# A Mamba layer's run-in: convolutions by tap sums, SiLU in one pass, softplus spread over three engines, the C copy moved by one place

### What does this kernel compute?

```python
xn = x / sqrt(mean(x * x) + 1e-6) * norm_w
x_proj, z = split(xn @ W_in)
xc = silu(causal_depthwise_conv(x_proj, conv_w, 4 taps) + conv_b)
dt_raw, Bp, Cp = split(xc @ W_x)              # 1, 16 and 16 columns
dt = softplus(dt_raw * w_dt + b_dt)
A_bar = exp(dt * -exp(A_log));  Bx = dt * Bp * xc
h = A_bar[t] * h + Bx[t];  y[t] = sum_n(h * Cp[t])   # 16 states
y = (y + xc * D_param) * silu(z)
out = y @ W_out + x
```

### What was edited?

In the first chunk three slices (0, 1 and 3) are convolved by VectorE taps, summed in `hc`; slice 2 stays on TensorE. VectorE interleaves the taps with the scaling of the projections. SiLU of the first chunk is one ScalarE activation (scale 2 on the half sums, and the full bias, a new column of `conv_h`, for slice 2). The squares of the two halves are added by VectorE ahead of the mean, which is then one product instead of two. The softplus argument of slice 0 comes from VectorE, those of slices 1 to 3 from GpSimd; before, all four came from ScalarE, whose own order of passes is changed as well. VectorE's two z copies move behind the first two scans. The C copy moves from slice 0 to slice 1, behind the decay. The second chunk's first slots move later.

```diff
-    SQ, MS, RSTD = -8, -7, (-6, 2)
-    XN_AT = 2
+    SQ, MS, RSTD = -8, -7, (-6, 5)
+    XN_AT = 6
-    XPROJ, XP = (2, 6, 10, 13), (7, 11, 15, 19)
+    XPROJ, XP = (5, 8, 11, 14), (8, 11, 15, 19)
-    FIRST_XP = {9: (0, 1), 10: (2,), 11: (3,)}
+    BY_TAPS = ((0, 1, 3), (0,))
-    EARLY = (2, 1)
...
# TensorE
-                        for k in range(KD):
+                        squares = range(KD) if j else (0,)
+                        for k in squares:
...
+                nc.tensor.matmul(ps_a[:, 1, :], one[32:33, :], rest[32:33, :], start=True, stop=True).then_inc(S["dtp_v"], 1)
+                c_row(0)
                 z(0, ZP[0])
-                c_row(0)
-                z(0, ZP[1])
                 b_row(0)
-                z(0, ZP[2])
-                z(0, ZP[3])
+                for c in range(1, CI):
+                    z(0, ZP[c])
...
# ScalarE
+                    if t in CV[j] and j == 0:
+                        c = CV[j].index(t)
+                        if c in BY_TAPS[0]:
+                            act.wait_ge(S["tap"], taps_done(0, c) + DCONV)
+                            nc.scalar.activation(xc[:, c, :], tap_sum(0, c), ACT.Silu, scale=2.0).then_inc(S["xc"], 1)
+                        else:
+                            act.wait_ge(S["conv"], conv_done(0, c))
+                            nc.scalar.activation(xc[:, c, :], fbank(0, c), ACT.Silu, scale=2.0,
+                                                 bias=conv_h[:, c, DCONV + 1:DCONV + 2]).then_inc(S["xc"], 1)
...
                 size(0)
-                value(0)
-                for c in range(CI):
-                    exponential(0, c)
-                    if c + 1 < CI:
-                        size(c + 1)
-                    if c == 0:
-                        c_row(0)
-                    if c >= 2:
-                        decay(0, c - 2)
-                    logarithm(0, c)
-                    if c + 1 < CI:
-                        value(c + 1)
+                exponential(0, 0)
+                logarithm(0, 0)
+                size(1)
+                c_row(0)
+                exponential(0, 1)
+                decay(0, 0)
+                logarithm(0, 1)
+                size(2)
+                exponential(0, 2)
+                logarithm(0, 2)
+                decay(0, 1)
+                size(3)
+                exponential(0, 3)
+                logarithm(0, 3)
...
                     for c in range(CI):
-                        if c == 0 and r:
-                            c_row(r)
                         if c >= (1 if r else 2):
                             decay(r, c)
                         if c == CI - 1 and r + 1 < ROWS:
                             decay(r + 1, 0)
                             b_row(r + 1)
+                        if c == 1 and r:
+                            c_row(r)
...
# GpSimd
                 normalised(0)
+                pool.wait_ge(S["value_0"], 1)
+                pool.wait_ge(S["row"], 1)
+                for c in range(1, CI):
+                    nc.gpsimd.tensor_scalar(uu[:, 0, c, :], dt_row, w_dt[:, c:c + 1], b_dt[:, c:c + 1],
+                                            ALU.mult, ALU.add).then_inc(S["v"], 4 if c == 1 else 2)
...
# VectorE
+                dve.wait_ge(S["sq"], 1)
+                nc.vector.tensor_tensor(sq[:, 0, :], sq[:, 0, :], sq[:, 1, :], ALU.add).then_inc(S["sum"], 1)
+                first_xp(0)
+                dve.wait_ge(S["pad"], 3)
+                tap_of(0, 0, 0)
+                tap_of(0, 0, 1)
+                first_xp(1)
+                tap_of(0, 0, 2)
+                first_xp(2)
+                tap_of(0, 0, 3)
+                tap_of(0, 1, 0)
+                first_xp(3)
+                for tap in range(1, DCONV):
+                    tap_of(0, 1, tap)
+                for tap in range(DCONV):
+                    tap_of(0, 3, tap)
                 for t in range(SQ, SLOTS):
                     front(0, t)
-                take_z(0)
-                take_z(1)
+                dve.wait_ge(S["dtp_v"], 1)
+                nc.vector.tensor_scalar(uu[:, 0, 0, :], ps_a[:, 1, :], w_dt[:, 0:1], b_dt[:, 0:1],
+                                        ALU.mult, ALU.add).then_inc(S["value_0"], 1)
+                nc.vector.tensor_copy(dt_row, ps_a[:, 1, :]).then_inc(S["row"], 1)
...
                         if r == 0 and c == 0:
                             step(0, 1)
+                        if r == 0 and c < 2:
+                            take_z(c)
```

More of the change, by code:

```diff
@@ L54 @@
 CI = DI // P
-PREPARED = 8
+PREPARED = 9
 DIAGONALS = CI * (DCONV + 1)
@@ L686, in prepare_mamba @@
     nc.gpsimd.tensor_copy(sel[:, :, :], row(sel32[:, :], P)).then_inc(step, 1)
+    nc.gpsimd.tensor_copy(conv_h[:, :, DCONV + 1], conv_b[:, :]).then_inc(step, 1)
     pool.wait_ge(step, 1)
@@ L769, in mamba @@
         ps_y = s.ps("ps_y", [P, CI, L])
-        names = "z_act u_pool b_in bx3 pad tap sq ms ln rstd xn xproj xp conv cv cth xc bc split dtp v abs exp soft dt u zp z_in zth z2 " \
+        names = "z_act u_pool b_in bx3 pad tap sq sum value_0 row dtp_v ms ln rstd xn xproj xp conv cv cth xc bc split dtp v abs exp soft dt u zp z_in zth z2 " \
                 "b_row c_row c_in ab bx scan kept hc hc_v y yz out x1"
@@ L774, in mamba @@
         hs = [hist[:, :, j * L:(j + 1) * L] for j in range(NCH)]
+        dt_row = hh[:, 1, 0, :]
         def fbank(j, c):
@@ L806, in bx_done, with taps_done, conv_done, tap_sum @@
             return CI + r
-        def on_pe(j, c):
-            return sum(CI - e for e in EARLY[:j]) + c + 1 - EARLY[j]
+        def taps_done(j, c):
+            return (len(BY_TAPS[0]) * j + BY_TAPS[j].index(c)) * DCONV
+        def conv_done(j, c):
+            return 1 + c if j else 1
+        def tap_sum(j, c):
+            return cv[:, c, :] if j else hc[:, c, :]
         with nc.Block() as block:
@@ L831, in front @@
                             pe.wait_ge(S["v"], v_done(j))
-                        for k in range(KD):
-                            last = nc.tensor.matmul(ps_f[:, :], mean[:, :], sq[:, k, :], start=k == 0, stop=k == KD - 1)
+                            pe.wait_ge(S["abs"], CI)
+                        else:
+                            pe.wait_ge(S["pad"], 3)
+                            pe.wait_ge(S["sum"], 1)
+                        squares = range(KD) if j else (0,)
+                        for k in squares:
+                            last = nc.tensor.matmul(ps_f[:, :], mean[:, :], sq[:, k, :], start=k == 0, stop=k == squares[-1])
                         last.then_inc(S["ms"], 1)
@@ L843, in front @@
                     for half in range(2):
-                        if t - 2 * half in CONV[j][EARLY[j]:]:
+                        if t - 2 * half in CONV[j] and CONV[j].index(t - 2 * half) not in BY_TAPS[j]:
                             c = CONV[j].index(t - 2 * half)
                             if half == 0:
-                                pe.wait_ge(S["xp"], j * CI + (CI if c else CI - 1))
-                                if c - (1 if j else 2) >= EARLY[j]:
-                                    pe.wait_ge(S["cth"], j * CI + c - (0 if j else 1))
+                                pe.wait_ge(S["xp"], j * CI + (CI if j else c + 1))
+                                if j and c > 1:
+                                    pe.wait_ge(S["cth"], c)
                             for tap in (2 * half, 2 * half + 1):
@@ L857, in front @@
                         if j and t == BC[j]:
-                            pe.wait_ge(S["cth"], (j + 1) * CI)
+                            pe.wait_ge(S["cth"], CI)
                         for c in (t - BC[j], t - BC[j] + 1):
@@ L948, in project_last @@
                                 last.then_inc(S["out"], 1)
-                pe.wait_ge(S["pad"], 3)
                 front(0, MS)
@@ L1010, in front @@
                         nc.scalar.activation(rstd[:, :], rstd[:, :], ACT.Exp, scale=-0.5).then_inc(S["rstd"], 1)
+                        if j == 0:
+                            act.preload_act_table_set("silu_and_others")
                     if t in XP and j:
@@ L1015, in front @@
                         nc.scalar.activation(xp[:, c, first:first + L], ps_f[:, :], ACT.Copy).then_inc(S["xp"], 1)
-                    if t in CV[j]:
+                    if t in CV[j] and j == 0:
[3 more added lines that the diff above has]
+                            nc.scalar.activation(xc[:, c, :], tap_sum(0, c), ACT.Silu, scale=2.0).then_inc(S["xc"], 1)
+                        else:
+                            act.wait_ge(S["conv"], conv_done(0, c))
+                            nc.scalar.activation(xc[:, c, :], fbank(0, c), ACT.Silu, scale=2.0,
+                                                 bias=conv_h[:, c, DCONV + 1:DCONV + 2]).then_inc(S["xc"], 1)
+                    if t in CV[j] and j:
                         c = CV[j].index(t)
@@ L1023, in front @@
                         half_b = conv_h[:, c, DCONV:DCONV + 1]
```

(37 more changed lines are left out.)

### What did one profiled run look like?

The page is one execution under the profiler, slowest core; times in us unless marked ns, Lnnn a source line. Parts: engine busy times, 40 slices in busy tenths (PEclk is TensorE's granted clock), DMA queues, the critical chain, the costliest instruction groups (busy, mean ns, idle before and its releaser), DMA issues. The chain is left out here.

```text
span 752.9 us, 16748 instructions; the slowest of 8 cores (748.6 to 752.9 us)
## 1 busy us (share of the span) xinstructions
PE 587.9 (78%) x6000; PEld 354.0 (47%) x6000; DVE 551.2 (73%) x1138; ACT 431.7 (57%) x1176; POOL 269.6 (36%) x287
## 2 busy tenths in 40 slices
PE   5968899999969887887666888878764785094998
PEld 2545578998854332332112433225343223073886
DVE  3975678888845788789889999998656294746633
ACT  2577777777753845555773556563537784524431
POOL 1300011111101197776876898883030000001432
PEclk9978799999979999998988999999885797586999
DMA  9220000000001000000000000000499300000000
GB/s 236 82 86 3 2 4 4 4 4 5 4 4 43 0 1 0 1 0 0 1 1 0 0 1 1 0 0 1 50 274 330 134 1 1 0 1 3 1 2 15
DMA packets 12922, 24.49 MB, mean 33 GB/s; under 512 B 3232, under 2 KB 7840, under 8 KB 12832
## 3 DMA queue, kind: packets, MB, share of 16 engines
q1 hardware_dynamic: 12832, 23.34, 11.0%
HBM read 23.07 MB, written 0.26 MB: 31 GB/s over the span
## 5 line engine op out<-in xcount | busy, mean ns | idle before, releaser
L1190 POOL TENSOR_TENSOR hc<-hh,cb 128x512 f32<-128x512 f32 x126 | 164.2, 1324 | 43.5 <-DVE hh L1336 40.2
L980 PE MATMUL ps_y<-hc,ident 128*128 128x512 f32 x256 | 139.2, 638 | 20.2 <-POOL hc L1190 18.0
L1095 ACT ACTIVATE ps_a<-dt,a_neg 128x512 f32<-128x512 f32 x128 | 86.8, 690 | 48.8 <-DVE hh L1336 47.8
L1336 DVE TENSOR_TENSOR_SCAN hh<-ps_a,bx 128x512 f32<-128x512 f32 x64 | 76.2, 1212 | 19.3 <-ACT ps_a L1095 19.1
L980 PEld LDWEIGHTS ps_y<-hc,ident 128*128 128x128 f32 x256 | 45.4, 196 | 80.9 <-POOL hc L1190 64.5
L1336 DVE TENSOR_TENSOR_SCAN hh<-ps_a,state,bx 128x512 f32<-128x512 f32 x64 | 78.9, 1270 | 4.4 <-ACT ps_a L1095 3.8
L500 POOL TENSOR_TENSOR hf<-og,tc 128x62 f32<-128x62 f32 (+2 forms) x66 | 21.0, 318 | 161.3 <-ACT tc L482 116.1
L1302 DVE TENSOR_TENSOR bx<-uu,ps_r 128x1536 f32<-128x1536 f32 x31 | 53.7, 1732 | 1.4 <-PE ps_r L889 1.3
L1171 POOL TENSOR_TENSOR bx<-uu,b 128x512 f32<-128x512 f32 x31 | 39.3, 1267 | 32.6 <-ACT b L1087 30.4
L398 PE MATMUL ps_o<-h,wq 128*128 128x32 f16 (+3 forms) x1216 | 48.6, 178 | 0.0
L431 PE MATMUL ps_if<-h,wq 128*128 128x64 f16 (+1 forms) x1024 | 41.0, 194 | 5.3 <-DVE h L530 1.1
(11 more groups left out here) (441 smaller groups left out, 1419.7 us busy)
## 6 DMA issues: line engine op xcount, KB each, us to landing
g_h<-in_h1T SPq DMA_DIRECT2D x1, 4096.0 KB, 30.0
g_h<-in_h2T SPq DMA_DIRECT2D x1, 4096.0 KB, 38.5
w_f<-in_w_f SPq DMA_DIRECT2D x2, 1024.0 KB, 13.3
w_ada<-in_w_ada SPq DMA_DIRECT2D x1, 1536.0 KB, 7.9
xT<-in_xT SPq DMA_DIRECT2D x2, 512.0 KB, 7.6
wx<-in_Wx SPq DMA_DIRECT2D x2, 512.0 KB, 9.0
wh<-in_Wh SPq DMA_DIRECT2D x1, 1024.0 KB, 9.8
w_in<-in_w_in SPq DMA_DIRECT2D x1, 1024.0 KB, 7.8
```

Source lines behind the costliest of these rows:

```text
L980: nc.tensor.matmul(ps_y[:, c, :], ident[:, :], hc[:, c, :], start=False, stop=n == DS - 1, skip_group_check=True).then_inc(S["y"], 1)
L1095: nc.scalar.activation(ps_a[:, i % 2, :], dt[:, j, c, :], ACT.Exp, scale=a_neg[:, c, n:n + 1]).then_inc(S["ab"], 1)
L1190: nc.gpsimd.tensor_tensor(hc[:, c, :], hh[:, r % 2, c, :], cb[:, r % 3, :], ALU.mult).then_inc(S["hc"], 1)
L1336: nc.vector.tensor_tensor_scan(hh[:, r % 2, c, :], ps_a[:, i % 2, :], bx[:, r % 2, c, :], state[:, n, c:c + 1] if j else 0.0, ALU.mult, AL ...
```

### What were the times without the change?

| quantity | before |
|---|---|
| time, median of 3 runs | 756.73 us |
| the profiled execution's own time | 754.66 us |
| its span (slowest core) | 752.9 us |
| spans of the 8 cores | 748.6 to 752.9 us |
| mean granted TensorE clock | 0.896 to 0.900 of full speed |
| busy, share of the span | PE 78%, DVE 73%, ACT 57%, POOL 36% |
| Mamba's first instruction | 223.21 us |
| first scan, first scan of the second chunk, start of the last scan | 257.05, 404.0, 515.1 us |

### Faster or slower?

Run time went down by 2.0%.

Nine runs of the changed kernel have a median of 742.89 us. Against fast runs of the kernel before, the ratio is 0.9803 (95% interval 0.9781 to 0.9824). That is 14.9 us off 756.73. The interval lies clear of 1, so the kernel did get faster; it reaches to both sides of a gain of 2%. (Executions in which one die ran slower are left out of the ratios.)

What follows compares the result with a forecast made beforehand. VectorE's recurrent scans were taken to set the order, held up by the run-in and by ScalarE inside the rows. Gains of 6.8 + 10 + 1.5 = 18.3 us turn 756.7 into 738.5 us, 731 to 747 eight times in ten.

Steps and rivals of the forecast that it cites:

- run-in: Chain from projection to first decay, ahead of the first scan: first scan 7 us earlier, 6.8 us kept at the fourth.
- rows of the first half: Rows of scans, 270 to 400 us: C copy behind the decay saves 10 us of 17.0 us of waits.
- second half: Rows of scans in the second half: a gain of 1.5 us.
- the 17.0 us of waits: Scans' waits like that behind ScalarE's C copy, twelve places between 270 and 400 us; 10 us taken as gain.
- fourth convolved slice: In the run-in, ahead of the B/C product: ready near 241.6 instead of 245.01, 3.4 us earlier.
- The softplus part: Run-in from fourth slice to first scan: ScalarE freed of values and some exponentials ahead of first decay; 3.6 us.
- The feared way to the other side: Later C copy delays next B broadcast 0.8 us in each of 31 rows: 25 us lost, some 775 us; slower 0.03.

### Why was the prediction right, and where its terms were not?

The forecast was 738.5 us, 18.3 us less than before, as a sum of 6.8 (run-in), 10 (rows of the first half) and 1.5 (second half). Measured were 742.89 us and a ratio of 0.9803, 14.9 us less, inside the range of 731 to 747. That the total came out so near is partly luck: the first chunk gained 4.7 us where 10 were forecast, the second 5.7 where 1.5 were, and the two errors nearly cancel.

**The main cause is the place of the C copy on ScalarE.** With that one move made in the old kernel, the time was 741.75 us and the ratio 0.9795, the whole of the gain. With it put back in the changed kernel the ratio was 0.9976. In the traces ScalarE's instructions follow each other in the order of the program. Ahead of the decay for slice 1 the copy made that decay, and the scan behind it, wait for a broadcast from TensorE. Behind the decay it no longer stands ahead of what a scan needs next. GpSimd's products now wait for it, 3.7 us in four places of the first chunk, while their waits for scans fell from 40.2 to 7.5 us over all rows.

**First half (the first chunk's rows), 10 us forecast of the 17.0 us of waits.** For the copy by itself the mechanism and the size were right: it shortens the first chunk by 9.4 us (147.1 to 137.7) on six cores and by 7.6 on two. The scans' waits for decays fell from 19.1 to 8.4 us over that chunk, a wait for a B broadcast shrank by 0.8, and a convolution tap by 0.8. The broadcast's wait is the clock's part of it: ahead of that broadcast stands a convolution that took 2.9 to 3.7 us at a partly lower granted clock on all cores before, and 1.99 us on these six. Part of this gain was given back. Four SiLU products on VectorE among the scans went from 714 to 1444 ns each, 2.9 us in all, because GpSimd is now busy beside them. The copy decides it: 714 with it at the old place, 1444 with it moved, whatever the rest of the kernel. This is what the Trainium skill says in "SBUF — State Buffer", section "Who interferes with whom": a VectorE instruction with two SBUF inputs contends with a GpSimd instruction that reads SBUF. The trace agrees: 0.67 us for a product that began while GpSimd was idle, 1.54 us for one beside a busy GpSimd.

**What the forecast left out: the moved slots.** The slots are the places among the first chunk's rows into which the second chunk's front part is dealt. The changed kernel's first chunk is not 9.4 but 4.7 us shorter. With the second chunk's root, normalisation and projections put back into their old slots, and nothing else, it fell by a further 4.2 us on like cores (those without, or those with, that slow convolution), and the ratio from 0.9803 to 0.9759 (intervals 0.9781 to 0.9824 and 0.9726 to 0.9792). The copy of the first projection stands directly ahead of a decay in both kernels. But its source, the normalised input from GpSimd, was moved from slot 2 to slot 6, so that the projection ends late, the copy waits 3.17 us for it, and a scan waits 2.83 us behind. It is the same kind of fault that the C copy's move removes: a copy that waits for TensorE, ahead of a decay that is needed. The prediction didn't mention the slots, though the diff changes them. Moved z copies, the values on GpSimd and the rest cost the first chunk about 0.5 us more (138.2 against 137.7); they were not tried one by one.

**Second half, 1.5 us forecast, 5.7 measured (111.2 to 105.5).** This term was mis-sized. The page before has 3.8 us of waits for decays there, and the forecast took less than half of them. In fact all go. Both windows, changed kernel second (length, then busy time of PE, PEld, DVE):

```profile
404.00:515.10 111.10, 91.65 (x228) 36.78 (x229) 106.54 (x91) 63.85 (x102) 95.72 (x78) 0.98 0.00 1
```

```profile
397.30:502.80 105.50, 90.48 (x227) 36.28 (x227) 105.22 (x90) 64.34 (x102) 95.32 (x78) 0.98 0.00 1
```

VectorE's idle time falls from 4.6 to 0.3 us, and its busy time by 1.3. The latter fits with the records of two scans in a row, which overlap (2.34 us for both, 1.22 for one alone), so that a scan that need not wait adds less.

**Run-in (from the block's first instruction, the squares, to its first scan), 6.8 us forecast at the fourth scan.** The forecast had the fourth convolved slice ready 3.4 us earlier; on the slowest cores of the two profiles it came 3.6 us earlier (3.9 in the median of the eight). Part of that is the third slice on VectorE, which takes work off TensorE's queue: with it back on TensorE the run-in was 1.8 us longer. The single SiLU pass and the added squares were not tried by themselves. The softplus part, from there to the first scan, was forecast at 3.6 us and gave 2.2 (2.7 in the median). The B broadcast waits there behind a z projection that ran at a granted clock of 0.50 and took 3.62 us on that core; at a clock of 1.0 one took 1.88, and the forecast priced neither the wait nor the clock. With the broadcast put ahead of the projection the wait was gone and the run-in 0.8 us shorter in the median. To the first scan the run-in fell by 6.6 us in the median of all cores (34.9 to 28.3) and by 5.8 us on the slowest cores (33.8 to 28.1); at the fourth scan of these it is 5.1 us, where 6.8 were forecast. Row 0 costs 0.7 us more from the first scan to the first triple product (11.5 against 10.8 us), for the z copies among other things.

**The balance** by stages on like cores: run-in -6.6, C copy -9.4 and -5.7, slots +4.2, rest of the first chunk +0.5: 17.0 us less. Medians of whole spans fell by 15.8 us. The squares start 1.3 us later in the profile of the changed kernel, and 1.0 to 2.0 us later in those of all the variants, in code that the variant with the C copy alone does not touch; I can't say why. So the run-in's gain and the slots' loss with that shift nearly cancel in the measured time, and the C copy's gain is what remains.

**The feared way to the other side**, that the later C copy would delay each B broadcast by 0.8 us in each of 31 rows, does not show. On five cores of the changed kernel the triple product `bx` waits for no broadcast in the first chunk after row 0. On the other three it waits once, 1.5 to 1.7 us, behind a convolution that ran partly at the lower clock (up to 3.45 us instead of 1.99). Before the change it waited 1.3 us once on every core, at the same place and behind a convolution of 2.9 to 3.7 us.

### What carries over to other kernels?

On an engine that runs in order, ask of every instruction in a steady loop what it waits for and which instruction behind it is needed soonest: a copy with slack, standing ahead of a decay without any, cost 15 us here. Ask the same of what feeds such an instruction: slots that made the source of another copy late gave 4 us of it back, without a change in the order around that copy. When a change holds constants that deal work out by slot, cost them like code; here they were the part of the diff that lost most. A wait removed on one engine wakes another beside it, so look for instructions that get longer as well as for waits that vanish.

### What did the runs show of the hardware?

- A product on VectorE with two SBUF inputs (128x512, float32) took 0.67 us when it began with GpSimd idle, and 1.31 to 1.59 us beside GpSimd's products of 1.27 us. When it began first, GpSimd paid: two of its products took 2.99 us instead of 2.49.
- TensorE's granted clock fell from 1.0 to 0.50 (the lower of its two levels, 1.2 of 2.4 GHz) in the changed run-in. On core 1 that was at 247.5 us, after idle gaps of 0.84 and 0.78 us between its groups of matmuls. In the kernel before, the softplus stretch stayed at 1.0, and so did the changed kernel's, on all eight cores, with three such gaps filled by matmuls that nobody reads. The Trainium skill, "TensorE: Matmul & The Clock Gate", section "A second HAM failure mode: psum-queue depth-cycling", tells of a kernel whose short idle times between groups of matmuls bring the lower level back; the trace agrees, as filling the gaps took the fall away.
- The lower clock made a projection of four passes take 3.62 us instead of 1.88.
- The same program lost the upper level in one row of the first chunk on three of eight cores and not on the others. There a convolution took 2.6 to 3.5 us instead of 1.99, and the chunk 1.4 to 1.8 us longer.
